# Adapter + quantized FFN on one core: one GpSimd power instruction gives the norm, its inverse and the cube of a later tile's inverse step

## The chip, the cores and the metric

The kernel runs on one core of a Trainium2 chip. The metric is the device time of one execution in microseconds (us), as the median of several runs; smaller is better. The engines are named as in the profile: PE (TensorE, the matrix engine), PEld (its weight loads), DVE (VectorE), ACT (ScalarE), POOL (GpSimd) and SP (which here only issues transfers).

## The reference

The input x is 16 tiles of 128 rows by 256 columns. Each tile has an adapter (one of 8, rank 16) added to a shared 256x256 weight. What follows is a feed-forward block with quantized weights (to -1, 0, 1) and quantized activations (per row, to 127 steps); the result is added to x.

```python
y    = x @ (W + s*Bm@A).T                        # adapter of this tile
gate = bit_linear(y, w_gate)                     # 256 -> 1024, y quantized per row
up   = bit_linear(y, w_up)
a    = up * square(relu(gate))
a    = a * rsqrt(mean(square(a)) + 1e-6) * g     # subln
out  = x + bit_linear(a, w_down)                 # 1024 -> 256, a quantized per row
# bit_linear: scale = 127/clip(max|x|, 1e-5); round(x*scale)/scale; weights: round(w/mean|w|) in -1..1
```

## The kernel before

The program is written for each engine by itself: five instruction streams, each executed in the written order, with semaphores between them. There are no loops over tiles at run time; every stream is a long hand-laid list of calls such as `product(7)` or `norm_root(5)`, where the number is the tile. The streams work on several tiles at once: while tile t is finished, tiles t+1 to about t+5 are in earlier steps. Most buffers are rings of 2, the small per-row columns are rings of 8.

A tile passes these steps. PE: `project(t)` (y in `y_ps`). DVE: `largest_y`, `step_y`, `inverse_step_y` (row maximum, quantization step, its reciprocal `y_inv`; L538 to L547). ACT or DVE: `round_y` (L368 on ACT, L590 on DVE) writes the rounded `y_q`. PE: `turn_q1` transposes it; ACT or DVE: `keep_q1` copies it out of PSUM (L355 on ACT, L585 on DVE). PE: `gate`, `up` (L1032, L1041). ACT: `relu_gate`, `square_relu` (L372, L360). DVE: `product` (L594) writes `prod`. ACT: `sum_squares` (L375) sums the squares of the 1024 products and of two more columns of `prod`, the second last of which holds a floor. POOL: `times_norm` (L243) multiplies by the norm weights into `prod_g`. DVE: `largest_z` (L598). POOL: `norm_root` (L248) raises the sum to the power 0.5. DVE: `step_z`, `inverse_step_z`, `inverse_norm`, `scale_out` (L604 to L614). POOL or ACT: `round_z` (L252 on POOL, L380 on ACT). PE: `turn_q2`; ACT or DVE: `keep_q2` (L364 on ACT, L619 on DVE). PE: `down` (L1065). DVE: `finish` (L626). SP stores the tile.

The floor column is made on DVE from `y_inv`: `inverse_cube(t)` (L550) forms the cube of `y_inv`, `floor_column(t)` (L554) multiplies it by a constant into `prod`, ahead of `sum_squares(t)`. `inverse_norm(t)` (L611) is the reciprocal of the norm, which only `scale_out(t)` reads.

The last tile is worked in halves (`product_half`, `times_norm_half`, `keep_q2_half` and so on). Before the tiles come the weights: for each of the six halves a sum of absolute values (`sum_abs`), a scaling (`scale_weights`) on ACT or DVE, and a `clip` to -1..1 on POOL (L238).

Of the kernel before, what the change touches and what calls it, by code (L numbers as in the profile page):

```python
# [19 lines left out]
ACT = mybir.ActivationFunctionType  # L20
ALU = mybir.AluOpType
# [14 lines left out]
def adapter_ffn(nc, x, x_rest, adapter_of, first_in, second_in, gate_wt, up_wt, down_wt, norm_w, out):  # L36
# [15 lines left out]
    with ExitStack() as ctx:  # L52
# [15 lines left out]
        def part_of(parts, t):  # L68
# [54 lines left out]
        y_max, y_step, y_inv, inv3, sum_sq, norm, norm_inv, z_max, z_step, z_scale, o_scale = (  # L123
            ring(n, 8, [P, 1])
            for n in ("y_max", "y_step", "y_inv", "inv3", "sum_sq", "norm", "norm_inv", "z_max", "z_step", "z_scale",
                      "o_scale"))
# [92 lines left out]
        def _(pool):  # L219
# [7 lines left out]
            nc.gpsimd.memset(half[:], 0.5).then_inc(s_half, 1)  # L227

# [37 lines left out]
            clip(1, 1)  # L266
            pool.wait_ge(s_mul[2][0], 1)
# [9 lines left out]
            pool.wait_ge(s_mul[2][1], 1)  # L277
            clip(2, 1)
            pool.wait_ge(s_prod, 3)
# [4 lines left out]
            times_norm(3)  # L284
            norm_root(3)
            round_z(2)
            norm_root(4)
            times_norm(4)
            round_z(3)
            times_norm(5)  # L290
# [8 lines left out]
            times_norm(7)  # L299
            round_z(6)  # L300
            norm_root(7)
            pool.wait_ge(s_prod, 9)
# [3 lines left out]
            pool.wait_ge(s_prod, 10)  # L306
# [5 lines left out]
            norm_root(10)  # L312
            times_norm(11)
            norm_root(11)
            round_z(10)
            pool.wait_ge(s_prod, 13)
            times_norm(12)
            round_z(11)
            norm_root(12)
            pool.wait_ge(s_prod, 14)  # L320
# [3 lines left out]
            times_norm(14)  # L324
            norm_root(14)
            round_z(13)
# [9 lines left out]
        def _(act):  # L336
# [16 lines left out]
            def keep_q1(t):  # L353
                act.wait_ge(s_qturn, t + 1)
                nc.scalar.activation(at(q1_t, t)[:].rearrange("p k t -> p (k t)"), q_ps, ACT.Identity,  # L355
                                     bias=-HALF_BIAS).then_inc(s_q1, 1)
# [5 lines left out]
            def keep_q2(t):  # L362
                act.wait_ge(s_zturn, t + 1)
                nc.scalar.activation(at(q2_t, t)[:], z_ps, ACT.Identity, bias=-HALF_BIAS).then_inc(s_q2, 1)  # L364
# [33 lines left out]

            act.wait_ge(s_half, 1)
# [4 lines left out]
            keep_xa(1)  # L404
# [4 lines left out]
            round_y(0)  # L409
            act.wait_ge(s_ffn[1][0], 16)  # L410
            sum_abs(1, 0)
            act.wait_ge(s_ffn[1][1], 16)
            sum_abs(1, 1)
            act.wait_ge(s_winv, 1)
            scale_weights(0, 0)
            keep_q1(0)
            act.wait_ge(s_winv, 2)
            scale_weights(1, 0)
            round_y(1)
            act.wait_ge(s_ffn[2][1], 16)  # L420
            sum_abs(2, 1)
            relu_gate(0)
            square_relu(0)
            round_y(2)
            relu_gate(1)
            keep_q1(2)
            square_relu(1)
            act.wait_ge(s_prod, 1)
            sum_squares(0)
            relu_gate(2)  # L430
            keep_q1(3)
# [3 lines left out]
            scale_weights(2, 1)  # L435
            round_y(5)
            relu_gate(3)
            act.wait_ge(s_prod, 3)
            sum_squares(2)
            square_relu(3)  # L440
            round_y(6)
            relu_gate(4)
            keep_q1(5)
            square_relu(4)
            act.wait_ge(s_prod, 4)
            sum_squares(3)
            keep_q1(6)
            round_y(7)
            relu_gate(5)
            act.wait_ge(s_prod, 5)  # L450
            sum_squares(4)
            square_relu(5)
            round_y(8)
            keep_q1(7)
            relu_gate(6)
            keep_q2(1)
            square_relu(6)
            round_y(9)
            relu_gate(7)
            act.wait_ge(s_col, 6)  # L460
            sum_squares(5)
            square_relu(7)
            round_y(10)
            keep_q2(2)
            relu_gate(8)
            sum_squares(6)
            keep_q2(3)
            square_relu(8)
            act.wait_ge(s_col, 8)
            sum_squares(7)  # L470
            keep_q1(10)
            round_y(11)
            relu_gate(9)
            keep_q2(5)
            square_relu(9)
            act.wait_ge(s_prod, 9)
            sum_squares(8)
            round_y(12)
            relu_gate(10)
            keep_q1(11)  # L480
            square_relu(10)
            keep_q2(6)
            act.wait_ge(s_col, 10)
# [3 lines left out]
            square_relu(11)  # L487
            sum_squares(10)
            keep_q2(7)
            relu_gate(12)  # L490
            round_y(14)
            square_relu(12)
            act.wait_ge(s_col, 12)
            sum_squares(11)
            relu_gate(13)
            keep_q2(9)
            square_relu(13)
            keep_q1(14)
            act.wait_ge(s_prod, 13)
            sum_squares(12)  # L500
            keep_q2(10)
            round_y(15)
            relu_gate(14)
            keep_q1(15)
            square_relu(14)
            act.wait_ge(s_prod, 14)
            sum_squares(13)
            round_z(12)
            act.wait_ge(s_last['gate'][0], 1)
            relu_gate_half(0)  # L510
            act.wait_ge(s_prod, 15)
            sum_squares(14)
            act.wait_ge(s_last['relu'][0], 1)
            square_relu_half(0)
            keep_q2(12)
            act.wait_ge(s_last['gate'][1], 1)
            relu_gate_half(1)
            act.wait_ge(s_last['relu'][1], 1)
# [3 lines left out]
            act.wait_ge(s_zq, 14)  # L522
# [3 lines left out]
            sum_squares_half(1)  # L526
            keep_q2(14)
            act.wait_ge(s_zscale, 16)
            round_z_half(1)

        @block.vector
        def _(dve):
# [68 lines left out]
            def step_z(t):  # L601
                if t != LAST:
                    dve.wait_ge(s_zmax, t + 1)
# [3 lines left out]
            def inverse_step_z(t):  # L607
                nc.vector.reciprocal(at(z_scale, t)[:], at(z_step, t)[:]).then_inc(s_zscale, 1)  # L608

            def inverse_norm(t):  # L610
                nc.vector.reciprocal(at(norm_inv, t)[:], at(norm, t)[:]).then_inc(s_ninv, 1)  # L611
# [51 lines left out]
            largest_y(0)  # L663
            step_y(0)
            inverse_step_y(0)
            add_weights(2)
            add_weights(3)
            dve.wait_ge(s_tot, 1)
            mean(0)
            add_weights(4)  # L670
            dve.wait_ge(s_winv, 1)
            scale_weights(0, 1)
            largest_y(1)
            add_weights(5)
            dve.wait_ge(s_tot, 2)
            mean(1)
            step_y(1)
            add_weights(6)
            inverse_cube(0)
            inverse_step_y(1)  # L680
            add_weights(7)
            dve.wait_ge(s_ffn[2][0], 16)
            sum_abs(2, 0)
            scale_weights(1, 1)
            dve.wait_ge(s_qturn, 2)
            keep_q1(1)
            largest_y(2)
            constants()
            step_y(2)
# [3 lines left out]
            floor_column(0)  # L693
            dve.wait_ge(s_winv, 3)
            scale_weights(2, 0)
            dve.wait_ge(s_up, 1)
            product(0)
            largest_y(3)
            step_y(3)
            inverse_cube(1)  # L700
            inverse_step_y(3)
            round_y(3)
            inverse_cube(2)
            floor_column(1)
            dve.wait_ge(s_up, 2)
            product(1)
            largest_y(4)
            dve.wait_ge(s_sq, 1)
            dve.wait_ge(s_inv3, 3)
            floor_column(2)  # L710
            step_y(4)
            inverse_step_y(4)
            inverse_cube(3)
            largest_z(0)
            dve.wait_ge(s_yinv, 5)
            inverse_cube(4)
            dve.wait_ge(s_norm, 1)
            step_z(0)
            dve.wait_ge(s_zstep, 1)
            inverse_step_z(0)  # L720
            largest_y(5)
            inverse_norm(0)
            step_y(5)
            down_constant()
            inverse_step_y(5)
            product(2)
            dve.wait_ge(s_qturn, 5)
            keep_q1(4)
            largest_z(1)
            largest_y(6)  # L730
            dve.wait_ge(s_norm, 2)
            step_z(1)
            step_y(6)
            floor_column(3)
            inverse_step_y(6)
            inverse_step_z(1)
            dve.wait_ge(s_sq, 3)
            floor_column(4)
            scale_out(0)
            dve.wait_ge(s_up, 4)  # L740
            product(3)
            keep_q2(0)
            largest_y(7)
            step_y(7)
            largest_z(2)
            inverse_step_y(7)
            dve.wait_ge(s_up, 5)
            product(4)
            inverse_norm(1)
            dve.wait_ge(s_norm, 3)  # L750
            step_z(2)
            dve.wait_ge(s_ninv, 2)
            scale_out(1)
            inverse_cube(5)
            dve.wait_ge(s_zstep, 3)
            inverse_step_z(2)
            largest_y(8)
            inverse_cube(6)
            step_y(8)
            finish(0)  # L760
            inverse_step_y(8)
            inverse_norm(2)
            largest_z(3)
            dve.wait_ge(s_up, 6)
            product(5)
            largest_y(9)
            dve.wait_ge(s_norm, 4)
            step_z(3)
            inverse_norm(3)
            step_y(9)  # L770
            dve.wait_ge(s_zstep, 4)
            inverse_step_z(3)
            dve.wait_ge(s_norm, 5)
            inverse_norm(4)
            inverse_step_y(9)
            scale_out(2)
# [580 lines left out]
```

## Time and profile before

| what | value |
| --- | --- |
| median of 3 runs | 92.11 us (92.01 to 92.86) |
| profiled execution, its own time | 92.92 us |
| span of the profiled execution, first to last instruction | 90.2 us |
| busy: PE, DVE, ACT, POOL | 79.0, 80.0, 78.3, 67.8 us |
| granted TensorE clock, mean | 0.999 |

The busy time of an engine counts a stretch once, however many of its instructions overlap in it. An instruction's duration on DVE and ACT runs to its last write, and the next instruction can start before that; what an instruction takes from its engine is the distance from its start to the start of the next one.

### The profile page before, as it was taken

Reading aid. Unit: us, or ns where it says so; the run is one execution under the profiler, and the core shown is the slowest. Engines: PE = TensorE matmul, PEld = TensorE weight load, DVE = VectorE, ACT = ScalarE, POOL = GpSimd, SP = SyncE. Lnnn points to the kernel's source line nnn. Section 1 sums busy time; section 2 is a strip of 40 time slices with the busy share of each in tenths; the row PEclk is TensorE's granted clock in tenths of the full one; section 3 lists DMA queues with packets and bytes.
Section 4 is the critical chain, followed back from the end, with each engine's and each line's share of the span. In section 5 each row is a group of like instructions: output and inputs, shape, how many; then the busy total and the mean of one; then the engine's idle time right before and its main releaser. Section 6 shows DMA issues by size and latency. Waiting matters only on the chain.

```text
span 90.2 us, 1763 instructions
## 1 busy us (share of the span) xinstructions
PE 79.0 (88%) x556; PEld 53.6 (59%) x564; DVE 80.0 (89%) x237; ACT 78.3 (87%) x123; POOL 67.8 (75%) x64
## 2 busy tenths in 40 slices
PE   3999787999799999999999999999989987876660
PEld 3977565765265656648587667667756563455430
DVE  1038799999999999999999999999999999999960
ACT  4235999999999999999999999999999999999300
POOL 4100047549999998989999999999999998999000
PEclk9999999999999999999999999999999999999999
DMA  2999999999900000100011011001101101111111
GB/s 36 378 296 401 407 418 365 393 404 354 311 28 4 0 0 7 58 0 0 3 55 56 17 51 58 4 0 62 58 6 59 58 14 45 66 50 58 59 58 58
DMA packets 6138, 10.72 MB, mean 119 GB/s; under 512 B 498, under 2 KB 4594, under 8 KB 6002
## 3 DMA queue, kind: packets, MB, share of 16 engines
q1 hardware_dynamic: 6128, 10.62, 33.0%
q8 instruction: 4, 0.07, 0.3%
q14 instruction: 4, 0.03, 0.1%
q10 hardware_dynamic: 2, 0.00, 0.0%
HBM read 8.52 MB, written 2.10 MB: 118 GB/s over the span
## 4 chain that ended last, share of the span: by engine, by line
POOL 34%; DVE 21%; PE 19%; DMA 8%; issue 8%; ACT 6%; SPq 1%; DVEq 0%; POOLq 0%
POOL prod_g L243 19%; POOL z_q L252 11%; DMA gate_raw<-in_gate_wt 8%; PE y_ps L1020 5%; DVE prod L594 5%; DVE z_max L598 4%; PE gate_ps L1032 4%; PE up_ps L1041 4%; PE o_ps L1065 3%; POOL norm L248 2%; ACT up_near L346 2%; DVE o_sb L626 2%; DVE y_max L538 2%; PE z_ps L1072 2%; DVE prod L630 1%
## 5 line engine op out<-in xcount | busy, mean ns | idle before, releaser
L243 POOL TENSOR_TENSOR prod_g<-prod,g_all 128x1024 f32<-128x1024 f32 x15 | 35.5, 2364 | 0.8 <-ACT z_q L380 0.4
L594 DVE TENSOR_TENSOR prod<-square,up_ps 128x1024 f32<-128x1024 f32 x15 | 18.2, 1210 | 0.0
L598 DVE TENSOR_REDUCE z_max<-prod_g 128x1 f32<-128x1024 f32 x15 | 18.1, 1208 | 0.0
L1065 PE MATMUL o_ps<-down_t,q_t 128*128 128x256 bf16 x120 | 15.6, 273 | 1.2 <-DVE o_sb L626 0.7
L375 ACT ACTIVATE squares<-prod 128x1026 bf16<-128x1026 f32 x15 | 16.6, 1108 | 0.0
L360 ACT ACTIVATE square<-relu 128x1024 f32<-128x1024 f32 x15 | 16.5, 1102 | 0.0
L372 ACT ACTIVATE relu<-gate_ps 128x1024 f32<-128x1024 f32 x15 | 15.8, 1056 | 0.0
L1020 PE MATMUL y_ps<-w_eff,x_t 128*128 x56 | 15.4, 397 | 0.5 <-ACT y_q L368 0.5
L1041 PE MATMUL up_ps<-up_t,q_t 128*128 128x512 bf16 x57 | 14.8, 379 | 0.5 <-DVE prod L594 0.2
L1032 PE MATMUL gate_ps<-gate_t,q_t 128*128 128x512 bf16 x55 | 14.3, 379 | 0.8 <-POOL gate_t L238 0.6
L252 POOL TENSOR_SCALAR z_q<-prod_g,z_scale 128x1024 f32<-128x1024 f32 x13 | 14.5, 1116 | 0.5 <-DVE z_scale L608 0.5
L1065 PEld LDWEIGHTS o_ps<-down_t,q_t 128*128 128x128 bf16 x120 | 11.2, 98 | 4.4 <-issue 1.0
L1020 PEld LDWEIGHTS y_ps<-w_eff,x_t 128*128 128x128 f32 x56 | 9.6, 189 | 2.7 <-issue 1.7
L364 ACT ACTIVATE q_t<-z_ps 128x1024 bf16<-128x1024 f16 x10 | 10.8, 1075 | 0.2 <-PE z_ps L1072 0.2
L1072 PE MATMUL z_ps<-ident_h,z_q 128*128 128x128 f16 x120 | 9.2, 219 | 1.7 <-DVE q_t L619 1.3
L1072 PEld LDWEIGHTS z_ps<-ident_h,z_q 128*128 128x128 f16 x120 | 7.5, 98 | 4.0 <-ACT z_q L380 1.2
L1032 PEld LDWEIGHTS gate_ps<-gate_t,q_t 128*128 128x128 bf16 x60 | 5.5, 98 | 6.3 <-issue 0.9
L1041 PEld LDWEIGHTS up_ps<-up_t,q_t 128*128 128x128 bf16 x60 | 5.5, 98 | 5.9 <-DVE prod L594 0.8
L248 POOL TENSOR_TENSOR norm<-sum_sq,half 128x1 f32<-128x1 f32 x16 | 8.7, 544 | 0.2 <-DVE sum_sq L634 0.2
L238 POOL TENSOR_SCALAR gate_t<-gate_raw 128x1024 bf16<-128x1024 int32 x2 | 2.1, 1039 | 8.4 <-DVE gate_raw L573 8.2
L626 DVE SCALAR_TENSOR_TENSOR o_sb<-o_ps,o_scale,x_res 128x256 f32<-128x256 f32 x16 | 7.6, 474 | 0.8 <-DVE o_scale L614 0.8
L368 ACT ACTIVATE y_q<-y_ps,y_inv 128x256 f32<-128x256 f32 x15 | 7.5, 497 | 0.1
(104 smaller groups left out, 131.7 us busy)
## 6 DMA issues: line engine op xcount, KB each, us to landing
out<-o_sb SPq DMA_DIRECT2D x16, 128.0 KB, 1.7
x_res<-in_x SPq DMA_DIRECT2D x2, 768.0 KB, 15.9
gate_raw<-in_gate_wt SPq DMA_DIRECT2D x2, 512.0 KB, 6.5
up_raw<-in_up_wt SPq DMA_DIRECT2D x2, 512.0 KB, 8.0
down_raw<-in_down_wt SPq DMA_DIRECT2D x2, 512.0 KB, 9.5
x_t<-in_x_rest SPq DMA_DIRECT2D x1, 1024.0 KB, 14.8
second<-in_second SPq DMA_DIRECT2D x1, 512.0 KB, 3.9
g_all<-in_norm_w SPq DMA_DIRECT2D x1, 512.0 KB, 10.5
```

The source lines that it names most:

```text
L243: nc.gpsimd.tensor_tensor(at(prod_g, t)[:], at(prod, t)[:, 0:I], g_all[:], ALU.mult).then_inc(s_pg, 1)
L252: nc.gpsimd.tensor_scalar(at(z_q, t)[:], at(prod_g, t)[:], at(z_scale, t)[:], MAGIC_H, ALU.mult, ALU.add).then_inc(s_zq, 1)
L360: nc.scalar.activation(at(square, t)[:], at(relu, t)[:], ACT.Square).then_inc(s_square, 1)
L372: nc.scalar.activation(at(relu, t)[:], gate_ps[:], ACT.Relu).then_inc(s_relu, 1)
L375: nc.scalar.activation(at(squares, t)[:], at(prod, t)[:], ACT.Square, scale=SHRINK, accum_out=at(sum_sq, t)[:]).then_inc(s_sq, 1)
L594: nc.vector.tensor_tensor(at(prod, t)[:, 0:I], at(square, t)[:], up_ps[:], ALU.mult).then_inc(s_prod, 1)
L598: nc.vector.tensor_reduce(at(z_max, t)[:], at(prod_g, t)[:], AX.X, ALU.max, apply_absolute_value=True).then_inc(s_zmax, 1)
L1020: last = nc.tensor.matmul(y_ps, x_t[:, t - EARLY, k, :], w, start=(k == 0), stop=(k == KD - 1))
L1032: last = nc.tensor.matmul(gate_ps[:, cols(h)], at(q1_t, t)[:, k, :], gate_t[k][:, cols(h)], start=(k == 0), stop=(k == KD - 1))
L1041: last = nc.tensor.matmul(up_ps[:, cols(h)], at(q1_t, t)[:, k, :], up_t[k][:, cols(h)], start=(k == 0), stop=(k == KD - 1))
L1065: last = nc.tensor.matmul(o_ps, at(q2_t, t)[:, b * P:(b + 1) * P], down_t[b // (KI // 2)][:, b % (KI // 2), :], start=(b == 0), stop=(b == ...
L1072: last = nc.tensor.transpose(z_ps[:, b * P:(b + 1) * P], as_half[:, b * P:(b + 1) * P, 0], ident_h[:])
```

## The change

`norm_root(t)` on POOL becomes one power instruction of 128 x 2 x 2 elements. Its two bases are the sum of squares of tile t and `y_inv` of tile t+2, each read twice; its exponents are 0.5 and -0.5 for the first, 3.0 and 3.0 for the second. It writes the norm and the inverse norm of tile t and the cube for tile t+2. The last two tiles have only the first base (128 x 1 x 2). `inverse_norm` is deleted on DVE, and `inverse_cube` remains only for tiles 0 and 1. So `floor_column(t+2)` comes after `norm_root(t)` on POOL.

All streams are laid out again. By the calls in them: DVE has 14 `inverse_cube` and 16 `inverse_norm` fewer, 5 `round_y` and 3 `keep_q1` more, and one `keep_q2_half` fewer; ACT has 5 `round_y` and 3 `keep_q1` fewer, one `round_z` more (tiles 9, 12 and 14 instead of 12 and 14) and one `keep_q2_half` more; POOL has one `round_z` fewer. PE has the same steps in another order, with 27 instead of 28 warm-up transposes. POOL's `clip(2, 1)` stands ahead of the first `times_norm` instead of between the second and the third. The two halves of the third weight change engines: `scale_weights(2, 0)` goes from DVE to ACT, `scale_weights(2, 1)` from ACT to DVE. SP's stream is the same.

```diff
+        exponents = sb("exponents", [P, 2, 2])
+        bases = ring("bases", 8, [P, 2])
+        powers = ring("powers", 8, [P, 2, 2])
+        sum_sq = [b[:, 0:1] for b in bases]
+        y_inv = [bases[(n - 2) % 8][:, 1:2] for n in range(8)]
+        norm = [p[:, 0, 0:1] for p in powers]
+        norm_inv = [p[:, 0, 1:2] for p in powers]
+        inv3 = [powers[(n - 2) % 8][:, 1, 0:1] for n in range(8)]
...
             def norm_root(t):
                 if t != LAST:
                     pool.wait_ge(s_sq, t + 1)
-                nc.gpsimd.tensor_tensor(at(norm, t)[:], at(sum_sq, t)[:], half[:], ALU.pow).then_inc(s_norm, 1)
+                count = 2 if t + 2 < TILES else 1
+                nc.gpsimd.tensor_tensor(at(powers, t)[:, 0:count, :],
+                                        at(bases, t)[:, 0:count].unsqueeze(2).to_broadcast([P, count, 2]),
+                                        exponents[:, 0:count, :], ALU.pow).then_inc(s_norm, 1)
...
             clip(1, 1)
+            pool.wait_ge(s_mul[2][1], 1)
+            clip(2, 1)
             pool.wait_ge(s_mul[2][0], 1)
             clip(2, 0)
             pool.wait_ge(s_prod, 1)
...
             round_z(0)
-            pool.wait_ge(s_mul[2][1], 1)
-            clip(2, 1)
-            pool.wait_ge(s_prod, 3)
             times_norm(2)
...
             times_norm(9)
             round_z(8)
             norm_root(9)
+            pool.wait_ge(s_prod, 11)
             times_norm(10)
-            round_z(9)
             norm_root(10)
...
# DVE, tiles 8 to 10, one stretch of its list
+            dve.wait_ge(s_o, 6)
             finish(5)
             largest_z(9)
+            keep_q2(7)
+            dve.wait_ge(s_norm, 10)
+            floor_column(11)
+            dve.wait_ge(s_zmax, 10)
+            step_z(9)
+            largest_y(14)
+            inverse_step_z(9)
             dve.wait_ge(s_up, 12)
             product(11)
-            inverse_norm(9)
...
# DVE and ACT, the last tile
             round_z_half(0)
+            scale_out(15)
...
             keep_q2_half(0)
-            inverse_norm(15)
-            dve.wait_ge(s_last['zturn'][1], 1)
-            keep_q2_half(1)
...
+            act.wait_ge(s_last['zturn'][1], 1)
+            keep_q2_half(1)
```

## Rows read from the trace of the kernel before

**Rows 1.** Busy time by engine in two stretches: PE, PEld, DVE, ACT, POOL.

```profile
44.00:76.00 32.00, 30.66 (x234) 20.93 (x236) 32.00 (x94) 32.00 (x49) 31.57 (x25) 1.00 0.12 38
20.71:83.49 62.78, 58.65 (x417) 38.35 (x422) 62.45 (x187) 62.49 (x98) 61.29 (x47) 1.00 0.16 51
```

**Rows 2.** The chain that ended last, shares of the span by engine.

```profile
POOL 34%; DVE 21%; PE 19%; DMA 8%; issue 8%; ACT 6%; SPq 1%; DVEq 0%; POOLq 0%
```

**Rows 3.** POOL in order of time: start, duration, line, operation.

```profile
20.71 2.37 POOL L243 TENSOR_TENSOR prod_g<-prod,g_all 128x1024 f32<-128x1024 f32 x1 [0.17 <-DVE prod L594]
...
27.52 1.03 POOL L238 TENSOR_SCALAR down_t<-down_raw 128x1024 bf16<-128x1024 int32 x1
...
52.95 2.35 POOL L243 TENSOR_TENSOR prod_g<-prod,g_all 128x1024 f32<-128x1024 f32 x1
55.30 1.11 POOL L252 TENSOR_SCALAR z_q<-prod_g,z_scale 128x1024 f32<-128x1024 f32 x1
56.38 0.54 POOL L248 TENSOR_TENSOR norm<-sum_sq,half 128x1 f32<-128x1 f32 x1
56.90 2.36 POOL L243 TENSOR_TENSOR prod_g<-prod,g_all 128x1024 f32<-128x1024 f32 x1
...
76.12 2.38 POOL L243 TENSOR_TENSOR prod_g<-prod,g_all 128x1024 f32<-128x1024 f32 x1 [0.40 <-ACT z_q L380]
...
82.94 0.55 POOL L248 TENSOR_TENSOR norm<-sum_sq,half 128x1 f32<-128x1 f32 x1 [0.16 <-DVE sum_sq L634]
```

**Rows 4.** Groups by line and form: busy us, mean ns of one, idle before.

```profile
L243 POOL TENSOR_TENSOR prod_g<-prod,g_all 128x1024 f32<-128x1024 f32 x15 | 35.5, 2364 | 0.8 <-ACT z_q L380 0.4 <-DVE prod L594 0.2
...
L256 POOL TENSOR_TENSOR prod_g<-prod,g_all 128x512 f32<-128x512 f32 x2 | 2.5, 1274 | 0.1
...
L248 POOL TENSOR_TENSOR norm<-sum_sq,half 128x1 f32<-128x1 f32 x16 | 8.7, 544 | 0.2 <-DVE sum_sq L634 0.2
...
L550 DVE TENSOR_SCALAR inv<-y_inv 128x1 f32<-128x1 f32 x16 | 4.2, 263 | 0.0
...
L611 DVE RECIPROCAL norm_inv<-norm 128x1 f32<-128x1 f32 x16 | 2.4, 150 | 0.0
```

**Rows 5.** DVE in order of time: the removed and the added steps.

```profile
21.44 0.48 DVE L590 TENSOR_SCALAR y_q<-y_ps,y_inv 128x256 f32<-128x256 f32 x1
21.84 0.27 DVE L550 TENSOR_SCALAR inv<-y_inv 128x1 f32<-128x1 f32 x1
...
45.23 0.26 DVE L550 TENSOR_SCALAR inv<-y_inv 128x1 f32<-128x1 f32 x1
45.41 0.15 DVE L611 RECIPROCAL norm_inv<-norm 128x1 f32<-128x1 f32 x1
45.48 0.19 DVE L604 TENSOR_SCALAR z_step<-z_max,norm 128x1 f32<-128x1 f32 x1
...
47.24 0.28 DVE L585 TENSOR_SCALAR q_t<-q_ps 128x256 bf16<-128x256 f16 x1
47.43 0.14 DVE L542 TENSOR_SCALAR y_step<-y_max 128x1 f32<-128x1 f32 x1
```

**Rows 6.** ACT in order of time: the steps taken from it and given to it.

```profile
49.95 0.41 ACT L355 ACTIVATE q_t<-q_ps 128x256 bf16<-128x256 f16 x1
50.22 0.50 ACT L368 ACTIVATE y_q<-y_ps,y_inv 128x256 f32<-128x256 f32 x1
50.59 1.04 ACT L372 ACTIVATE relu<-gate_ps 128x1024 f32<-128x1024 f32 x1
...
74.72 1.25 ACT L380 ACTIVATE z_q<-prod_g,z_scale 128x1024 f32<-128x1024 f32 x1
75.76 0.70 ACT L384 ACTIVATE relu<-gate_ps 128x512 f32<-128x512 f32 x1
```

**Rows 7.** The end of the last tile: ACT's last rounding, DVE's second half copy.

```profile
84.59 0.72 ACT L396 ACTIVATE z_q<-prod_g,z_scale 128x512 f32<-128x512 f32 x1 [1.02 <-DVE z_scale L608]
...
86.16 0.42 DVE L648 TENSOR_SCALAR q_t<-up_ps 128x512 bf16<-128x512 f16 x1
```

More of the change, by code:

```diff
@@ L227, in _ @@
             nc.gpsimd.memset(half[:], 0.5).then_inc(s_half, 1)
+            for part, exponent in ((exponents[:, 0, 0:1], 0.5), (exponents[:, 0, 1:2], -0.5), (exponents[:, 1, :], 3.0)):
+                nc.gpsimd.memset(part, exponent)
             pool.wait_ge(s_first, 16)
@@ L284, in _ @@
             times_norm(3)
+            round_z(2)
             norm_root(3)
-            round_z(2)
-            norm_root(4)
+            pool.wait_ge(s_prod, 5)
             times_norm(4)
             round_z(3)
+            norm_root(4)
             times_norm(5)
@@ L607, in inverse_step_z @@
             def inverse_step_z(t):
+                dve.wait_ge(s_zstep, t + 1)
                 nc.vector.reciprocal(at(z_scale, t)[:], at(z_step, t)[:]).then_inc(s_zscale, 1)
-            def inverse_norm(t):
-                nc.vector.reciprocal(at(norm_inv, t)[:], at(norm, t)[:]).then_inc(s_ninv, 1)
             def scale_out(t):
@@ L692, in _ @@
             mean(2)
-            floor_column(0)
+            inverse_cube(0)
             dve.wait_ge(s_winv, 3)
-            scale_weights(2, 0)
+            scale_weights(2, 1)
             dve.wait_ge(s_up, 1)
             product(0)
+            constants()
             largest_y(3)
+            keep_q1(2)
             step_y(3)
-            inverse_cube(1)
             inverse_step_y(3)
+            floor_column(0)
             round_y(3)
-            inverse_cube(2)
-            floor_column(1)
@@ L717, in _ @@
+            product(2)
             dve.wait_ge(s_norm, 1)
+            dve.wait_ge(s_zmax, 1)
             step_z(0)
-            dve.wait_ge(s_zstep, 1)
+            largest_y(5)
             inverse_step_z(0)
-            largest_y(5)
-            inverse_norm(0)
             step_y(5)
-            down_constant()
+            floor_column(2)
             inverse_step_y(5)
-            product(2)
-            dve.wait_ge(s_qturn, 5)
-            keep_q1(4)
+            scale_out(0)
+            round_y(5)
@@ L729, in _ @@
             largest_z(1)
+            dve.wait_ge(s_norm, 2)
+            floor_column(3)
             largest_y(6)
-            dve.wait_ge(s_norm, 2)
+            dve.wait_ge(s_zmax, 2)
             step_z(1)
             step_y(6)
-            floor_column(3)
+            inverse_step_z(1)
             inverse_step_y(6)
[L736 to L740, printed above, removed]
             product(3)
-            keep_q2(0)
+            largest_z(2)
@@ L743, in _ @@
             largest_y(7)
+            scale_out(1)
             step_y(7)
[L745 to L749, printed above, removed]
             dve.wait_ge(s_norm, 3)
             step_z(2)
[L752 to L755, printed above, removed]
+            floor_column(4)
+            inverse_step_y(7)
+            round_y(7)
             inverse_step_z(2)
+            dve.wait_ge(s_up, 5)
@@ L757, in _ @@
+            keep_q1(6)
+            scale_out(2)
+            product(4)
             largest_y(8)
-            inverse_cube(6)
+            largest_z(3)
             step_y(8)
-            finish(0)
[L761 to L765, printed above, removed]
+            dve.wait_ge(s_norm, 4)
+            floor_column(5)
+            inverse_step_y(8)
+            dve.wait_ge(s_up, 6)
+            keep_q1(7)
+            step_z(3)
@@ L766, in _ @@
+            product(5)
+            inverse_step_z(3)
+            dve.wait_ge(s_o, 1)
+            finish(0)
             largest_y(9)
-            dve.wait_ge(s_norm, 4)
-            step_z(3)
-            inverse_norm(3)
+            scale_out(3)
             step_y(9)
-            dve.wait_ge(s_zstep, 4)
-            inverse_step_z(3)
+            largest_z(4)
+            dve.wait_ge(s_up, 7)
+            keep_q1(8)
+            dve.wait_ge(s_zmax, 5)
             dve.wait_ge(s_norm, 5)
-            inverse_norm(4)
+            step_z(4)
@@ L775, in _ @@
             inverse_step_y(9)
-            scale_out(2)
-            floor_column(5)
-            largest_z(4)
-            scale_out(3)
-            step_z(4)
+            inverse_step_z(4)
+            round_y(9)
+            dve.wait_ge(s_o, 2)
+            finish(1)
             floor_column(6)
-            dve.wait_ge(s_zstep, 5)
-            inverse_step_z(4)
-            dve.wait_ge(s_up, 7)
             product(6)
             largest_y(10)
+            largest_z(5)
+            step_y(10)
@@ L787, in _ @@
             scale_out(4)
-            step_y(10)
-            dve.wait_ge(s_qturn, 9)
-            keep_q1(8)
             inverse_step_y(10)
-            finish(1)
-            largest_z(5)
-            inverse_cube(7)
             dve.wait_ge(s_norm, 6)
-            inverse_norm(5)
             step_z(5)
+            floor_column(7)
             dve.wait_ge(s_up, 8)
             product(7)
+            dve.wait_ge(s_qturn, 10)
+            keep_q1(9)
+            inverse_step_z(5)
+            keep_q2(3)
@@ L800, in _ @@
             largest_y(11)
-            dve.wait_ge(s_zstep, 6)
-            inverse_step_z(5)
-            floor_column(7)
-            keep_q1(9)
+            finish(2)
             step_y(11)
-            scale_out(5)
-            inverse_cube(8)
-            dve.wait_ge(s_o, 3)
-            finish(2)
             largest_z(6)
+            inverse_step_y(11)
+            dve.wait_ge(s_up, 9)
+            product(8)
+            dve.wait_ge(s_zmax, 7)
             dve.wait_ge(s_norm, 7)
-            inverse_norm(6)
@@ L869, in _ @@
-            inverse_step_y(14)
             dve.wait_ge(s_o, 7)
             finish(6)
-            floor_column(11)
-            inverse_cube(13)
-            dve.wait_ge(s_qturn, 14)
-            keep_q1(13)
+            inverse_step_y(14)
             largest_z(10)
-            keep_q2(8)
+            round_y(14)
             dve.wait_ge(s_norm, 11)
+            dve.wait_ge(s_zmax, 11)
             step_z(10)
             floor_column(12)
-            dve.wait_ge(s_zstep, 11)
+            dve.wait_ge(s_up, 13)
@@ L882, in _ @@
+            product(12)
             inverse_step_z(10)
-            dve.wait_ge(s_o, 8)
-            finish(7)
-            product(12)
-            inverse_cube(14)
-            scale_out(9)
             largest_z(11)
+            dve.wait_ge(s_qturn, 15)
+            keep_q1(14)
             largest_y(15)
             dve.wait_ge(s_norm, 12)
+            dve.wait_ge(s_zmax, 12)
             step_z(11)
-            inverse_norm(10)
+            scale_out(8)
             step_y(15)
-            finish(8)
+            finish(7)
@@ L895, in _ @@
             inverse_step_y(15)
-            floor_column(13)
-            inverse_norm(11)
-            dve.wait_ge(s_yinv, 16)
-            inverse_cube(15)
-            inverse_step_z(11)
+            scale_out(9)
             dve.wait_ge(s_up, 14)
             product(13)
+            floor_column(13)
+            inverse_step_z(11)
+            dve.wait_ge(s_o, 9)
+            finish(8)
+            dve.wait_ge(s_norm, 13)
+            floor_column(14)
             largest_z(12)
+            keep_q2(10)
@@ L904, in _ @@
+            dve.wait_ge(s_zmax, 13)
+            step_z(12)
             dve.wait_ge(s_o, 10)
             finish(9)
-            dve.wait_ge(s_norm, 13)
-            step_z(12)
-            floor_column(14)
+            inverse_step_z(12)
+            product(14)
             scale_out(10)
-            inverse_norm(12)
-            dve.wait_ge(s_zstep, 13)
-            inverse_step_z(12)
-            keep_q2(11)
-            dve.wait_ge(s_up, 15)
-            product(14)
-            dve.wait_ge(s_os, 11)
@@ L921, in _ @@
             dve.wait_ge(s_norm, 14)
-            inverse_norm(13)
+            dve.wait_ge(s_zmax, 14)
             step_z(13)
-            dve.wait_ge(s_o, 12)
-            dve.wait_ge(s_os, 12)
-            finish(11)
-            dve.wait_ge(s_zstep, 14)
+            dve.wait_ge(s_o, 11)
+            finish(10)
+            scale_out(12)
             inverse_step_z(13)
+            dve.wait_ge(s_last['up'][0], 1)
             dve.wait_ge(s_last['sqr'][0], 1)
             product_half(0)
+            floor_column(15)
             largest_z(14)
-            scale_out(12)
+            dve.wait_ge(s_o, 12)
+            finish(11)
+            dve.wait_ge(s_zmax, 15)
             dve.wait_ge(s_norm, 15)
```

415 lines of the change are left out of this document (196 added, 219 removed).

## Prediction

> **What bounds the kernel now.** I read first which engines are full. Between 44 and 76 us DVE and ACT are busy all 32.00 us and POOL 31.57 us, PE less; over the whole run of tiles, from the first `times_norm` to the end of the last `norm_root`, DVE, ACT and POOL leave 0.33, 0.29 and 1.49 us of 62.78 idle [rows 1]. So three engines are bounds at once, and what an edit takes from one is worth only as much as the other two can follow. Then the chain of waits: it goes through POOL for 34% of the span, more than through any other engine [rows 2]. Third, the order of time on POOL, which says why: from 52.95 to 56.90 us its three steps for a tile, multiply, round and power, stand back to back and make a period of 3.95 us [rows 3]. One microsecond more on POOL for each tile would therefore be one microsecond more for each of some 15 tiles. That is the point to watch, since the change loads POOL's power instruction.
>
> **DVE.** The durations would mislead: `inverse_cube` and `inverse_norm` have means of 263 and 150 ns [rows 4], but the next instruction starts 0.18 us after an `inverse_cube` (45.23 to 45.41) and 0.07 us after an `inverse_norm` (45.41 to 45.48) [rows 5]. I count by these distances. Removed: 14 x 0.18 + 16 x 0.07 = 2.52 + 1.12 = 3.64 us. (By the durations it would be 14 x 0.263 + 16 x 0.150 = 6.1 us; the end of each lies under its successor.) Added: five `round_y` at 0.40 us (21.44 to 21.84) and three `keep_q1` at 0.19 us (47.24 to 47.43) [rows 5], together 2.57 us. Net through the tiles: 1.07 us less. Where the small steps had filled the time between `step_z` and its reciprocal, which needs it, another step must now stand; a pair side by side would cost about a tenth of a microsecond each time (an estimate, from the 0.07 to 0.19 us that such small steps take in rows 5).
>
> **ACT.** It gives five `round_y` at 0.37 us (50.22 to 50.59) and three `keep_q1` at 0.27 us (49.95 to 50.22) to DVE and takes one `round_z` at 1.04 us (74.72 to 75.76) [rows 6]: -1.85 - 0.81 + 1.04 = 1.62 us less.
>
> **POOL, all but the power.** One `round_z` fewer: 1.08 us (55.30 to 56.38) [rows 3]. `clip(2, 1)`, 1.03 us, leaves the stretch of the tiles (it stood at 27.52) and goes ahead of the first `times_norm` [rows 3]. If it fits into idle time there, POOL gains 1.03 us; if it pushes the first `times_norm` back by its own length, nothing; and if the scaling that now runs on ACT ahead of `clip(2, 0)` comes late, the start can slip by another microsecond or so (an estimate: ACT's pass of 128x1024 in rows 6 takes 1.04 us). Ends -1.0 and +1.0; I take half a microsecond gained, nearer to the first, since all of POOL's work ahead of the tiles is six such clips. Queued behind a late clip would be `times_norm(0)`, and behind that the whole chain of POOL. Net: 1.6 us less.
>
> **The power instruction** is the unknown: the trace has it with one column only, at 0.544 us [rows 4], and takes 0.52 us from POOL (56.38 to 56.90) [rows 3]. How much of that is the instruction and how much the column? The multiply of 1024 columns takes 2.364 us and that of 512 takes 1.274 [rows 4]: 2.13 ns for each column and 0.18 us for the instruction. So 0.36 us of the 0.544 belong to the power. At the low end that is paid once, and a column more costs what it costs in the multiply: 3 x 2.13 ns, 0.006 us an instruction, 0.1 us in all. (A price below nothing is excluded: the instruction does more of the same.) At the high end each column pays it: 3 x 0.36 = 1.08 us for the 14 instructions with four columns and 0.36 for the two with two columns, 15.8 us in all. The ends are far apart. I take 0.02 us an instruction, 0.3 us in all, near the low end: in the nearest rows, those of the same two-input instruction on POOL, the price is mostly that of starting, and a column is cheap. This is a choice, not a reading; it decides the sign.
>
> A rule speaks against taking work from DVE to POOL. POOL's multiplies here took 2.35 to 2.38 us, at 52.95 and 56.90 beside a DVE without a gap, and as much elsewhere [rows 1, 3]. The Trainium skill, Perfetto Trace Analysis, section Optimizing Scalar/DVE Operations, says that the two engines share an SBUF read port and that moving work between them might not help. By it, the 3.64 us would come back in part as slower instructions on either side; the evenness of the multiplies bears against that.
>
> **The end.** `keep_q2_half(1)` moves to ACT, and `inverse_norm(15)` no longer stands ahead of it. On DVE it took 0.42 us; ACT's pass over the same half takes 0.72 us when it rounds, a longer pass [rows 7]. ACT is free then, and the copy's input comes last anyway. I count 0.1 to 0.3 us lost there and as much won by the `inverse_norm` and `scale_out` that are gone or earlier: nothing. If ACT were not free, the 0.3 would stay.
>
> **The new order of waits.** `floor_column(t+2)` now waits for `norm_root(t)`, and `sum_squares(t+2)` waits for it. Queued behind it on DVE are `step_z` and the products; behind `sum_squares` on ACT, the next relu. Two tiles are 7.9 us of POOL's period [rows 3]; sum, power and floor column together take some 2 us, so it is hidden as long as POOL does not put the power long after its sum. I cost it at nothing; without that cover each late power would cost DVE up to its own 0.5 us.
>
> **The sum.** DVE 1.07, ACT 1.62, POOL 1.6 - 0.3 = 1.3 us less: the least relieved engine sets the pace, so 1.1 us. The profiled execution took 92.92 us, span 90.2 and 2.7 around it, 0.8 above the median of 92.11; I take the gain from each: 91.8 for a like execution, 91.0 for the median. Its own range goes from 91.2 (half of the slack of one engine unused) to 89.6: with the idle time of the tiles closed as well, DVE has 1.4, ACT 1.9 and POOL 2.8 us, and a shorter start or end can add about one.
>
> **Rivals.**
>
> A. The gain is absorbed: within 1% of before, which is about what a measurement of this kernel can tell from no change. POOL carries on at 3.95 us a tile, as between 52.95 and 56.90 us, since for most tiles its three steps remain; or the first `times_norm` slips by the microsecond above. For it: the full POOL and its share of the chain [rows 1 to 3]. Against it: POOL is the one of the three with idle time to close. Time: 91.2 to 93.0, say 91.9.
>
> B. Slower: the power pays by column. POOL's stretch would grow by 15.8 - 1.6 = 14.2 us, less its 1.49 us of idle time: 104.8 to 106.3 us. It decides from the point where 16 times the surcharge eats 1.6 + 1.5 us: 0.19 us, that is a power of 0.73 us; above 0.25 us (0.79 us a power) the kernel is over 1% slower, and at 0.35 us it takes about 95. For it: 0.36 us is a lot for one column, as if the power were worked out step by step. Against it: the price of starting in all other rows of POOL.
>
> C. The new wait shows: if powers come up to half a microsecond late in most of the 14 tiles with a `floor_column` behind them, and half of that falls on a full DVE, 14 x 0.25 = 3.5 us less the gain of 1.1: about 94.5 us. For it: DVE has no idle time to take it up [rows 1]. Against it: the two tiles of cover.
>
> D. By the shared port, the five `round_y` that come to DVE slow POOL: at most their 2.0 us, so 92.1 - 1.1 + 2.0 = 93.0 us. The multiplies of 2.35 to 2.38 us [rows 3] speak against more than 0.03 us each. The sentence of the Trainium skill quoted above is this one's rule.
>
> **How the numbers follow.** Forecast 0.46 (91.0 us), A 0.28, B 0.19, C 0.05, D 0.02. Faster by over 1%: 0.46. Within 1%: A and most of D, 0.29. Slower: B, C and the rest, 0.25. The range of 89.6 to 95.0 leaves out the larger half of B (0.13) and a few hundredths below. The forecast's own range is 89.6 to 91.2.
>
> **What would show it.** The group of the power instruction in the changed profile decides first: a mean up to 0.6 us is the forecast, over 0.73 is B. POOL's tile period should stay near 3.95 us, or fall where `round_z(9)` is gone; its first `times_norm` should start within a microsecond of 20.71. DVE's busy time should fall by about one microsecond with the gaps still closed; idle time of DVE before `floor_column` put down to the norm would be C; multiplies over 2.4 us, D. I am wrong if the power is dear, or if the list of one engine is laid so that another's relief is spent waiting.

## Result and profile after

The changed kernel takes 97.11 us (median of 4 runs, 96.0 to 97.31) against 92.16 us before: a ratio of 1.049, 95% interval 1.043 to 1.056. It is slower by 4.95 us, outside the range of 89.6 to 95.0. The profiled execution took 97.31 us, its span is 94.8 us. Here and below, a ratio is of the executions in the fast state alone, while a median in us is of all, so it can differ a little from the quotient of the medians.

The first thing to read is the group of the power instruction. These are POOL's groups by line and form (busy us, mean ns of one); they answer to [rows 4].

```profile
L251 POOL TENSOR_TENSOR prod_g<-prod,g_all 128x1024 f32<-128x1024 f32 x15 | 35.7, 2381 | 0.2
...
L257 POOL TENSOR_TENSOR powers<-bases,exponents 128x4 f32<-128x4 f32 x14 | 14.4, 1025 | 0.0
...
L257 POOL TENSOR_TENSOR powers<-bases,exponents 128x2 f32<-128x2 f32 x2 | 1.4, 702 | 0.4 <-DVE bases L653 0.4
```

One column took 544 ns, two take 702, four take 1025: the power pays about 0.16 us for each column and 0.38 for itself. One of the four columns is a copy that nothing reads (the cube is written twice); at 0.16 us it alone takes about 14 x 0.16 = 2.2 us of POOL. Three columns would carry the same results; no run shows what that would gain. POOL in order of time, which answers to [rows 3]:

```profile
19.83 2.05 POOL L246 TENSOR_SCALAR down_t<-down_raw 128x1024 bf16<-128x1024 int32 x2 [1.82 <-DVE down_raw L596]
21.84 2.37 POOL L251 TENSOR_TENSOR prod_g<-prod,g_all 128x1024 f32<-128x1024 f32 x1
...
56.15 2.41 POOL L251 TENSOR_TENSOR prod_g<-prod,g_all 128x1024 f32<-128x1024 f32 x1
58.49 1.16 POOL L263 TENSOR_SCALAR z_q<-prod_g,z_scale 128x1024 f32<-128x1024 f32 x1
59.58 1.05 POOL L257 TENSOR_TENSOR powers<-bases,exponents 128x4 f32<-128x4 f32 x1
60.56 2.40 POOL L251 TENSOR_TENSOR prod_g<-prod,g_all 128x1024 f32<-128x1024 f32 x1
...
87.62 0.70 POOL L257 TENSOR_TENSOR powers<-bases,exponents 128x2 f32<-128x2 f32 x1 [0.43 <-DVE bases L653]
```

The period of a tile is now 4.41 us (56.15 to 60.56) where it was 3.95: multiply 2.34, round 1.09, power 0.98, the last of which was 0.52. The other two engines lost their fullness to POOL. The same two stretches as in [rows 1], the second from the first `times_norm` to the end of the last power (columns: length, then busy PE, PEld, DVE, ACT, POOL), and the chain:

```profile
44.00:76.00 32.00, 30.24 (x222) 20.26 (x223) 29.80 (x78) 30.49 (x45) 32.00 (x22) 1.00 0.09 30
21.84:88.32 66.48, 59.36 (x422) 38.29 (x421) 62.05 (x164) 61.71 (x92) 65.88 (x46) 1.00 0.13 42
```

```profile
POOL 60%; DVE 13%; PE 13%; issue 10%; ACT 1%; DVEq 0%; POOLq 0%
```

DVE and ACT, which left at most 0.33 us of the stretch idle before, now leave 4.4 and 4.8 us; POOL leaves 0.60, and holds 60% of the chain instead of 34%. Within the tiles, what DVE waits for is nearly always POOL (a line gives the waiting tile, who released it, the us in total, how many times, the longest):

```profile
DVE z_max L621 <- POOL prod_g L251: 1.8, 4, 0.8
DVE z_step L625 <- POOL powers L257: 1.5, 5, 0.4
...
DVE prod L577 <- POOL powers L257: 0.6, 2, 0.4
```

**The sum after the fact**, on POOL, by distances from start to start: the power takes 14 x 0.46 + 2 x 0.16 = 6.8 us more, `round_z` 1.1 less, the clip that left the stretch 1.0 less, idle time 0.9 less (1.49 to 0.60). That makes 3.8; the stretch grew from 62.78 to 66.48 us, by 3.7. The stretch begins 1.13 us later (21.84 for 20.71), and what follows its end is 0.2 us shorter. 3.7 + 1.1 - 0.2 = 4.6 us is what the span grew by.

### The profile page after: what moved, and what is told of

It reads as the page before. It is cut to its first block, busy times and chain, and to the rows that moved or that the text cites. A ratio compares the mean times of both kernels' runs of the same rounds, so it can differ in the third digit from the quotient of the medians.

```text
span 94.8 us, 1736 instructions
## 1 busy us (share of the span) xinstructions
PE 81.4 (86%) x563; PEld 54.4 (57%) x563; DVE 79.2 (84%) x214; ACT 78.7 (83%) x117; POOL 73.4 (77%) x66
## 4 chain that ended last, share of the span: by engine, by line
POOL 60%; DVE 13%; PE 13%; issue 10%; ACT 1%; DVEq 0%; POOLq 0%
POOL prod_g L251 34%; POOL z_q L263 14%; POOL powers L257 10%; PE z_ps L970 4%; DVE w_eff L584 4%; POOL down_t L246 2%; PE up_ps L981 2%; DVE y_max L561 1%; PE y_ps L1006 1%; PE y_ps L995 1%; DVE o_sb L645 1%; PE o_ps L1051 1%; PE q_ps L974 1%; DVE down_raw L596 1%; DVE up_raw L596 1%
## 5 line engine op out<-in xcount | busy, mean ns | idle before, releaser
L1018 PE MATMUL gate_ps<-gate_t,q_t 128*128 128x512 bf16 x60 | 15.4, 379 | 1.6 <-DVE q_t L608 1.2
L382 ACT ACTIVATE squares<-prod 128x1026 bf16<-128x1026 f32 x15 | 15.9, 1062 | 0.5 <-DVE prod L617 0.5
L257 POOL TENSOR_TENSOR powers<-bases,exponents 128x4 f32<-128x4 f32 (+1 forms) x16 | 15.8, 985 | 0.4 <-DVE bases L653 0.4
L368 ACT ACTIVATE square<-relu 128x1024 f32<-128x1024 f32 x15 | 15.9, 1057 | 0.1
L1025 PE MATMUL up_ps<-up_t,q_t 128*128 128x512 bf16 x60 | 15.4, 379 | 0.5 <-DVE prod L617 0.5
L379 ACT ACTIVATE relu<-gate_ps 128x1024 f32<-128x1024 f32 x15 | 15.3, 1020 | 0.5 <-PE gate_ps L1018 0.5
L263 POOL TENSOR_SCALAR z_q<-prod_g,z_scale 128x1024 f32<-128x1024 f32 x12 | 13.6, 1137 | 0.0
L371 ACT ACTIVATE q_t<-z_ps 128x1024 bf16<-128x1024 f16 x10 | 10.2, 1016 | 0.2 <-PE z_ps L1058 0.2
L561 DVE TENSOR_REDUCE y_max<-y_ps 128x1 f32<-128x256 f32 x16 | 6.7, 418 | 0.4 <-PE y_ps L1006 0.2
```

Source lines behind the costliest of these rows:

```text
L257: nc.gpsimd.tensor_tensor(at(powers, t)[:, 0:count, :], at(bases, t)[:, 0:count].unsqueeze(2).to_broadcast([P, count, 2]), exponents[:, 0: ...
L263: nc.gpsimd.tensor_scalar(at(z_q, t)[:], at(prod_g, t)[:], at(z_scale, t)[:], MAGIC_H, ALU.mult, ALU.add).then_inc(s_zq, 1)
L368: nc.scalar.activation(at(square, t)[:], at(relu, t)[:], ACT.Square).then_inc(s_square, 1)
L382: nc.scalar.activation(at(squares, t)[:], at(prod, t)[:], ACT.Square, scale=SHRINK, accum_out=at(sum_sq, t)[:]).then_inc(s_sq, 1)
L1018: last = nc.tensor.matmul(gate_ps[:, cols(h)], at(q1_t, t)[:, k, :], gate_t[k][:, cols(h)], start=(k == 0), stop=(k == KD - 1))
L1025: last = nc.tensor.matmul(up_ps[:, cols(h)], at(q1_t, t)[:, k, :], up_t[k][:, cols(h)], start=(k == 0), stop=(k == KD - 1))
```

## Experiments

Theory: the width of the power is the loss, since POOL has no room for it. Rivals: the new wait of `floor_column` for the power, or the new lists, or the later start.

**1. The wide power alone, in the kernel before.** Four columns of the same sum of squares, of which only the first is used.

```diff
+        exponents = sb("exponents", [P, 2, 2])
+        powers = ring("powers", 8, [P, 2, 2])
+        norm = [p[:, 0, 0:1] for p in powers]
...
+            nc.gpsimd.memset(exponents[:], 0.5)
...
-                nc.gpsimd.tensor_tensor(at(norm, t)[:], at(sum_sq, t)[:], half[:], ALU.pow).then_inc(s_norm, 1)
+                count = 2 if t + 2 < TILES else 1
+                nc.gpsimd.tensor_tensor(at(powers, t)[:, 0:count, :],
+                                        at(sum_sq, t)[:].unsqueeze(2).to_broadcast([P, count, 2]),
+                                        exponents[:, 0:count, :], ALU.pow).then_inc(s_norm, 1)
```

> The kernel before, with its power instruction widened to 128x2x2 (the last two tiles 128x1x2) of the sum of squares alone; only its first column is used, nothing else changes, no wait is new. Theory (each column of the power costs POOL about 0.16 us, and POOL has no room for it): power at 1.02 us instead of 0.54, 14 x 0.48 + 2 x 0.16 = 7.05 us more on POOL, less at most its 1.5 us of idle time: 97.7 to 99.2 us. Rival (the new wait of floor_column and the new lists cost the time, the wider power is hidden): 92.0 to 92.5 us.

Measured: 97.76 us against 92.46, ratio 1.060 (1.054 to 1.066). No list and no wait is new, DVE keeps all its work, and the kernel loses 5.3 us. The group of its four-column power, its stretch from the first `times_norm` to the last power, and its chain:

```profile
L254 POOL TENSOR_TENSOR powers<-sum_sq,exponents 128x4 f32<-128x4 f32 x14 | 14.2, 1013 | 0.0
```

```profile
21.13:89.42 68.29, 60.08 (x424) 38.06 (x422) 63.31 (x187) 63.40 (x98) 67.89 (x47) 1.00 0.14 45
```

```profile
POOL 64%; PE 14%; issue 11%; DVE 7%; POOLq 0%; DVEq 0%
```

The stretch is 5.5 us longer than before; the power's 6.8 us less the 1.1 us of idle time that POOL gave up (1.49 to 0.40) are 5.7, near that. The width alone makes the kernel POOL's.

**2. The price by width.** Eight small instructions in POOL's idle time at the start of the kernel before, results unused.

```diff
+            nc.gpsimd.memset(rung_x[:], 7.0)
+            nc.gpsimd.memset(rung_e[:, 0:12], 0.5)
+            nc.gpsimd.memset(rung_e[:, 12:14], -0.5)
+            nc.gpsimd.memset(rung_e[:, 14:16], 3.0).then_inc(s_rung, 1)
...
+            for n, (width, at_e, op) in enumerate(((4, 0, ALU.mult), (1, 0, ALU.pow), (1, 15, ALU.pow), (2, 0, ALU.pow),
+                                                   (3, 0, ALU.pow), (4, 0, ALU.pow), (4, 12, ALU.pow), (8, 0, ALU.pow))):
+                nc.gpsimd.tensor_tensor(rungs[n][:, 0:width], rung_x[:, 0:width], rung_e[:, at_e:at_e + width], op)
```

> The kernel before, with eight small instructions put into POOL's idle time at the start, results unused: a multiply of 4 columns, then powers of 1 column (exponent 0.5), 1 (3.0), 2, 3, 4, 4 (two exponents -0.5 and two 3.0) and 8 columns, all with plain inputs. Theory: about 0.38 us plus 0.16 us a column, whatever the exponent: 0.54, 0.54, 0.70, 0.86, 1.02, 1.02, 1.66 us; the multiply 0.19. Rival (the broadcast input or the exponent 3.0 made it dear): plain powers of 4 columns near 0.6 us, or the one of exponent 3.0 dearer than that of 0.5. Rival (a step at some width): 2 and 4 columns off the line.

One execution, groups by form (busy us, mean ns of one):

```profile
L271 POOL TENSOR_TENSOR rung<-rung_x,rung_e 128x4 f32<-128x4 f32 x3 | 2.2, 735 | 0.1
L271 POOL TENSOR_TENSOR rung<-rung_x,rung_e 128x8 f32<-128x8 f32 x1 | 1.6, 1632 | 0.0
L271 POOL TENSOR_TENSOR rung<-rung_x,rung_e 128x1 f32<-128x1 f32 x2 | 1.1, 590 | 0.0
L271 POOL TENSOR_TENSOR rung<-rung_x,rung_e 128x3 f32<-128x3 f32 x1 | 0.8, 849 | 0.0
L271 POOL TENSOR_TENSOR rung<-rung_x,rung_e 128x2 f32<-128x2 f32 x1 | 0.7, 698 | 0.0
```

The first group mixes the multiply, which is the shortest of the eight at 201 ns, with two powers: (3 x 735 - 201) / 2 = 1002 ns for each power of four columns. From two columns to eight it is (1632 - 698) / 6 = 156 ns a column, without a step, and 386 ns for the instruction. The inputs here are plain, so the broadcast of the change costs little if anything (1002 ns here, 1013 and 1025 with it). The two powers of one column have a mean of 590, not 544. In order of time the one with exponent 0.5 starts at 4.75 us, the one with 3.0 at 5.28 and the next instruction at 5.87: 0.53 us from start to start against 0.59, so the exponent 3.0 took 0.06 us more, once. With four columns the exponent makes no such difference: the power with 0.5 throughout and the one with -0.5 and 3.0 each take POOL 0.97 to 0.98 us from start to start.

**3. The change at a width that costs nothing.** Waits and lists are those of the changed kernel; the inverse norm and the cubes from tile 2 on are not computed but are constants set at the start, so the output is not the reference's.

```diff
+            for n, tile in enumerate(powers):
+                nc.gpsimd.memset(tile[:, 0, 1:2], 1.0)
+                if n < 6:
+                    nc.gpsimd.memset(tile[:, 1, 0:1], 1.0)
...
-                count = 2 if t + 2 < TILES else 1
-                nc.gpsimd.tensor_tensor(at(powers, t)[:, 0:count, :],
-                                        at(bases, t)[:, 0:count].unsqueeze(2).to_broadcast([P, count, 2]),
-                                        exponents[:, 0:count, :], ALU.pow).then_inc(s_norm, 1)
+                nc.gpsimd.tensor_tensor(at(norm, t), at(sum_sq, t), exponents[:, 0, 0:1], ALU.pow).then_inc(s_norm, 1)
```

> The changed kernel with a power of one column and nothing in place of the other three: inverse norm and the cubes from tile 2 on are not computed but are constants set at the start (so the output's scale is not the reference's); every wait and list is that of the changed kernel, and floor_column still waits for the power. It is the change at a width that costs nothing. Theory (width is all): the forecast's other terms hold, 90.5 to 91.5 us. Rival (the new wait, the lists or the start lose too): 92.5 us or more.

Measured: 90.95 us against 92.22, ratio 0.986 (0.981 to 0.991). This is the experiment that separates the two halves of the prediction: with the width at nothing, the time comes out at the forecast's 91.0 us. `floor_column` still waits for the power here, and the lists are new; the gain survives both, and DVE shows no idle time that is put down to the power. Its chain has changed hands, and all three engines are nearly full again:

```profile
ACT 57%; PE 21%; DVE 14%; issue 3%; POOL 1%; POOLq 0%; DVEq 0%
```

```profile
44.00:76.00 32.00, 31.65 (x243) 21.10 (x242) 32.00 (x85) 32.00 (x49) 31.18 (x24) 1.00 0.10 34
```

**4. One column, the rest back on DVE.** `inverse_norm(t)` stands right behind `step_z(t)`, the cubes two tiles behind their `y_inv`.

```diff
+                nc.gpsimd.tensor_tensor(at(norm, t), at(sum_sq, t), exponents[:, 0, 0:1], ALU.pow).then_inc(s_norm, 1)
...
             step_z(9)
+            inverse_norm(9)
...
             inverse_step_y(14)
+            dve.wait_ge(s_yinv, 13)
+            inverse_cube(12)
```

> The changed kernel with the power back to one column, and inverse_norm and the 14 cubes back on DVE, in the new lists. Theory (width): POOL loses 7.05 us and DVE gets its 3.6 us back, so DVE is the bound again: 91 to 93.5 us, POOL with idle time. Rival (the new lists lose by themselves): 96 us or more, since all lists stay. Rival (the start is a microsecond late): first times_norm near 21.8 us, and the time a microsecond above the kernel before, 93 us.

Measured: 93.93 us, ratio 1.014 (1.007 to 1.022); just above the 91 to 93.5 us expected (by the ratio some 93.5 us). The chain has 62% on DVE, and POOL now waits for DVE:

```profile
POOL z_q L260 <- DVE z_scale L628: 3.7, 7, 0.7
```

So the lists are laid for a DVE without these operations. They are worth having only if POOL does the work cheaply.

**5. Two columns: norm and inverse norm,** the cubes on DVE.

```diff
+                nc.gpsimd.tensor_tensor(at(powers, t)[:, 0, :], at(sum_sq, t).to_broadcast([P, 2]),
+                                        exponents[:, 0, :], ALU.pow).then_inc(s_norm, 1)
```

> The changed kernel with two columns in the power, norm and inverse norm of one tile; the 14 cubes are back on DVE, so floor_column no longer depends on the power. Theory (width): power 0.70 us, POOL 14 x 0.32 = 4.5 us less than in the changed kernel: about 92.6 us, at most 94 as DVE gets 2.5 us back; so between the one-column variant and the changed kernel by the columns. Rival (floor_column's wait for the power): as fast as the one-column variant, since that wait is gone in both.

Measured: 92.77 us, ratio 1.008 (1.004 to 1.012), the power at 691 ns. This is near the theory's 92.6 us, but it lies below the variant with one column, where a place between that and the changed kernel was expected. The two intervals overlap, so that it is faster is not shown; that it is not slower fits a kernel that DVE bounds at 0.70 us a power. In experiment 7, at the same price and with less work on DVE, DVE still holds 65% of the chain and POOL 1%.

**6. The start.** In the changed kernel four warm-up transposes stand between the two products `times_a(0)` and `times_a(1)`, ahead of `lora_first`; DVE waited 2.4 us for its first `w_eff` where it had waited 1.2.

```diff
             times_a(0)
-            stay_warm(z_bank, 4)
```

> The changed kernel without the four warm-up transposes that it puts ahead of the first adapter products; in its trace they hold DVE's first w_eff by about 1.2 us. Theory (width, with POOL full from the first clip of the third weight on): the products come earlier, but POOL's start follows the scaled weight halves; at most 0.9 us less, 96.2 to 97.1 us. Rival (the start is what was lost): 0.9 to 1.2 us less, and the rest of the gap stays unexplained by the start.

Measured: 96.33 us, ratio to before 1.044 (1.035 to 1.053), against 1.049 for the changed kernel. In its trace DVE's wait is back at 1.13 us and the first `times_norm` starts at 21.02 us instead of 21.84. The granted clock stays at its full 2.4 GHz level (mean 0.999). That the transposes made that wait is not shown: DVE waited 2.3 us for its first `w_eff` in experiment 1, whose start is that of the kernel before, 1.2 us in experiment 4, which has the transposes, and 1.8 us in experiment 9, which has not. The wait differs that much between profiled executions by itself. The intervals of the times overlap as well; the next runs repeat the question.

**7. Two columns chosen by price: norm and cube.** Each column costs POOL the same; the cube spares DVE 0.18 us, the inverse norm 0.07.

```diff
+                nc.gpsimd.tensor_tensor(at(powers, t)[:, 0:count, 0], at(bases, t)[:, 0:count], exponents[:, 0:count, 0],
+                                        ALU.pow).then_inc(s_norm, 1)
...
             step_z(9)
+            inverse_norm(9)
```

> The changed kernel with two columns in the power: the norm of tile t and the cube for tile t+2; the inverse norm is back on DVE, right behind step_z. Theory (each column costs POOL 0.16 us; the cube spares DVE 0.18 us, the inverse norm only 0.07): POOL as in the variant with norm and inverse norm, DVE 1.4 us less than there, and that one was bound by DVE: 91.5 to 92.3 us. Rival (a floor_column that waits for the power costs time): slower than that variant, 93 us or more, since only here floor_column waits again.

Measured: 92.14 us against 92.41, ratio 0.995 (0.990 to 0.999), 1.3% below the pair with the inverse norm. Here `floor_column` waits for the power again, and the time went down: the rival of the wait falls. The chain:

```profile
DVE 65%; PE 21%; issue 9%; ACT 1%; POOL 1%; DVEq 0%; POOLq 0%
```

**8 and 9. The same, and the free width, without the four transposes.**

> The same without the four warm-up transposes ahead of the first adapter products, which took 0.8 us off the changed kernel. Theory: 0.5 to 0.8 us less again, 90.8 to 91.7 us, faster than the kernel before by up to 1.5%. Rival (the start matters only while POOL is the bound): the same time as with them.

> The changed kernel at a width that costs nothing (one-column power; inverse norm and cubes constants, not computed), without the four warm-up transposes. Theory (the start is a cost of its own, beside the width): 0.5 to 0.8 us less than with them, 90.2 to 90.5 us. Rival (it counts only while POOL is the bound): 90.9 us as with them.

Measured: the pair 91.97 us, just above what was expected, ratio 0.988 (0.983 to 0.994); the free width 90.39 us, 0.978 (0.973 to 0.983). Three times the transposes' absence lowers the ratio, by 0.005, 0.006 and 0.008, each within overlapping intervals. That they cost something even where POOL is not the bound is likely, by the three like signs; that it works through an earlier `times_norm` is not shown, since in the profiles of the free width that one starts at 21.25 us with them and at 21.38 without.

The pair without transposes is faster than both kernels, than the one before by 1.2% by the ratio; the medians of all executions, 91.97 and 92.41 us, differ by 0.5%. It has 14 x 0.16 = 2.2 us of width on POOL instead of 6.8, and all three engines are at the limit again between 44 and 76 us:

```profile
44.00:76.00 32.00, 30.90 (x235) 20.85 (x237) 31.91 (x90) 31.67 (x48) 31.80 (x25) 1.00 0.10 34
```

## Why the prediction was wrong, point by point

**The power instruction: the step that failed.** The prediction took 0.02 us of surcharge an instruction, "near the low end", because in the nearest rows a column is cheap. It measured 0.48 us by duration and 0.46 by distance with four columns, 0.16 with two: 6.8 us in all where 0.3 stood. The high end, 1.08 us, was too high by 0.60: of the 0.36 us that set the power apart from a multiply, 0.16 are paid by column and 0.20 once. A single row of width one can't divide a price, and the rows chosen to divide it were another operation's. The multiply takes 2.13 ns a column here and the power 156, some seventy times as much: the price of a column goes by the operation. The Trainium skill, GPSIMD Engine Reference, section 3.1, gives about 2.6 cycles an element, at 1.2 GHz, for an add with two inputs, which makes 2.2 ns an element (an estimate from these two figures). This kernel's multiply agrees with it.

**Rival B was the case, at under half of its price.** Its times of 104.8 to 106.3 us rest on a surcharge of 1.08 us an instruction. Its own line, with the measured 0.48 us (7.05 us in all by duration), gives 92.1 - 1.6 - 1.5 + 7.05 = 96.1 us; its turning point of 0.73 us a power lies well below 1.025. It was given 0.19.

**What bounds the kernel:** right. POOL's back-to-back period was the point to watch, and it grew by the power's 0.46 us, 3.95 to 4.41.

**DVE and ACT:** the total came out (experiment 3 took 90.95 us where the sum gave 91.0), in part by luck. In the profile of that run the stretch from the first `times_norm` to the end of the last power is 60.83 us, 1.95 less than before, where 1.1 was forecast; but it begins 0.54 us later (21.25 for 20.71), which the sum did not hold. And its chain lies with ACT (57%), not with DVE, the engine that the sum took to set the pace. Counting by distance gave DVE's smaller figure; by durations on both sides it would have been 6.08 - 3.24 = 2.8 us.

**POOL, all but the power:** `round_z` as counted. Of the clip half a microsecond was taken as gained; the trace shows none. `clip(2, 1)` and `clip(2, 0)` stand together at 19.83 and the first `times_norm` starts 1.13 us later, about one clip of 1.0 us: the second of the three outcomes that were given. Where the start of POOL's clips differs, the distance shows it better: from the first clip to the first `times_norm` it is 9.1 to 9.2 us in the eight profiles with the new lists and 8.0 to 8.3 in the three with the old ones.

**The waits (C) and the port (D):** neither made the loss. The sign named for C is there, 0.6 us of DVE's idle time before `floor_column`, but it goes with the late power: experiments 3 and 7 keep `floor_column` behind the power, show none of it and are faster than before. POOL's multiplies take 2.38 us as a mean against 2.36; a few reach 2.40 and 2.41, the edge of D's sign, but from start to start it is 2.34 (56.15 to 58.49), as before (52.95 to 55.30 in [rows 3] is 2.35). The Trainium skill, Perfetto Trace Analysis, section Optimizing Scalar/DVE Operations, says that DVE and GpSimd share an SBUF read port and that a move between them might not help. Here the move lost by the price of the operation, and POOL's multiplies kept their distance from start to start.

**The end:** the part after the last power is 0.2 us shorter (6.5 for 6.7 us); nothing was forecast.

**A (absorbed):** not the case at this width.

## What to carry to other kernels

Before a small instruction is widened "for the price of its start", measure it at two widths: an operation's price by column isn't the engine's, and eight such instructions fit into an engine's idle time at the start of the kernel they are meant for. On an engine whose steps stand back to back, multiply the surcharge by the number of times it occurs before counting what another engine gains. Where columns cost the same, take the one that spares the other engine most: for 0.16 us of POOL the cube spared 0.18 us of DVE and the inverse norm 0.07, and the pair with the cube was 1.3% faster than the pair with the inverse norm. And count the columns that nothing reads: a 2 x 2 layout for three results paid for four.

## What the runs showed of the hardware

POOL's power of 128 partitions costs 0.386 us and 0.156 us a column (698 ns at two, 849 at three, 1002 at four, 1632 at eight), in a line over that span; a multiply of four columns took 201 ns. An exponent of 3.0 took 0.59 us from start to start at one column, against 0.53 for 0.5, each measured once; with four columns, two of them at 3.0, nothing of it shows (0.98 against 0.97).
